# A four-in-one graph network on one core: chunk-innermost source one-hots, 64-column blocks of h and reaction sums, and one register load a unit

## What was changed

The source one-hots of a turn are laid out with the chunk innermost (`ohs[lane, chunk]`) and compared from two bf16 operands: a constant `lanes4` and a bf16 copy of the window's source indices, `src_b`. TensorE loads its weights from them at a stride of four. The first source one-hots of a window are made before the last products of the window ahead are added, and the transposes of a window's records move behind its second turn on TensorE, their copy behind its fourth on ScalarE.

Blocks of `h3` and of the reaction's sums lie 64 columns apart instead of 48, so that one table serves both (the sums then take four PSUM banks of eight blocks and are reduced in four pieces); the relation layers' sums double the target block's entry for their 128 columns. Both tables of a unit lie side by side, and one load of 25 registers a unit replaces loads of 20 and 5, and in the reaction the further one of 20. In the relation layers the load for unit u+1 is issued ahead of the last two matmuls of unit u-1's sums. In the reaction, 0.1 xj + 5 moves from VectorE to ScalarE, while VectorE multiplies.

```diff
@@ -46,6 +46,7 @@
 
 
 KS = 6 * CH + 4
+HCOLS = 64
 UTURNS = 5
 UCH = UTURNS * GRP
 UNITS = TURNS // UTURNS
...
@@ -212,14 +213,16 @@
         same_at = lay2.at
         same = lay2([SLOTS, TILES], BF16)
         ef_in = lay2([3, SLOTS * CH])
-        ef_kept = lay2([SLOTS, CH])
+        ef_kept = nodes[:, T:T + SLOTS * CH].rearrange("p (s c) -> p s c", s=SLOTS)
         stack = lay2([2, SLOTS, KS], BF16)
         windows_at = lay2.at
         recw = lay2([WINS, WCH, 4])
         adj_row = lay2([WINS, WCH], I32)
         typeoh = lay2([WCH, REL], BF16)
         cnt_row = lay2([WINS, WTURNS], I32)
-        ohs = lay2([2, GRP, P], BF16)
+        ohs = lay2([2, P, GRP], BF16)
+        lanes4 = lay2([P, GRP], BF16)
+        src_b = xT[:, 4, 0:WCH // 2].bitcast(BF16)
         ohd = lay2([2, GRP * P], BF16)
         need_i = lay2([2 * NWIN], I32)
         stack_out = nodes[:, 0:T].bitcast(BF16).rearrange("p (k e) -> p k e", k=2)
@@ -339,12 +342,9 @@
         recs = lay([NCH, 4])
         srcT = lay([3, UCH * P], BF16)
         ohsT = lay([2, UCH * P], BF16)
-        h3 = lay([BLOCKS, 3 * CH], BF16)
+        h3 = lay([BLOCKS, HCOLS], BF16)
         hres = lay([BLOCKS, CH])
-        b48_row = lay([NCH], I32)
-        b16_row = lay([NCH], I32)
-        d128_row = lay([TURNS], I32)
-        d48_row = lay([TURNS], I32)
+        unit_cells = lay([UNITS, UCH + UTURNS], I32)
         rel_at = lay.at
         ohe = lay([2, UCH, P])
         spread = lay([2, UCH, HID])
...
@@ -594,8 +594,9 @@
             for k in range(2):
                 sp.wait_ge(S(f"row_out{k}"), 32 * ((TURNS // WTURNS + 1 - k) // 2))
             sp.dma_start(recs.rearrange("p j k -> p (j k)"), grid).then_inc(S("recs_in"), 16)
-            for row, table in ((b48_row, tab_d[1:2, :]), (b16_row, tab_d[2:3, :]), (d128_row, turn_d[1:2, :]), (d48_row, turn_d[2:3, :])):
-                sp.dma_start(row[0:1, :], table).then_inc(S("rel_rows_in"), 16)
+
+            sp.dma_start(unit_cells[0:1, :, 0:UCH], tab_d[1:2, :].rearrange("a (u c) -> a u c", c=UCH)).then_inc(S("rel_rows_in"), 16)
+            sp.dma_start(unit_cells[0:1, :, UCH:], turn_d[1:2, :].rearrange("a (u c) -> a u c", c=UTURNS)).then_inc(S("rel_rows_in"), 16)
 
             def load_row(k, to, u, n, used, lag, sem):
                 if n >= 3:
@@ -809,11 +810,6 @@
 
             def window_products(w):
                 pe.wait_ge(S(f"recw_in{w % WINS}"), 48 * (w // WINS + 1))
-                if w:
-                    pe.wait_ge(S("row_copied"), w)
-                for k in range(2):
-                    mm = pe.transpose(ps[0:WCH, 0, k * P:(k + 1) * P], recw[:, w % WINS, :, k], ident[:, :])
-                mm.then_inc(S("row_turned"), 1)
                 _, cols = nc.values_load_multi_w_load_instructions(
                     cnt_row[0:1, w % WINS, :], engines=[ENG.PE], min_val=0, max_val=(BLOCKS - 1) * REL,
                     skip_runtime_bounds_check_because="the table holds block numbers that the DVE clamps to the last block")
@@ -825,7 +821,7 @@
                     if g >= 3:
                         pe.wait_ge(S("adj_added"), GRP * (g - 2))
                     for k in range(GRP):
-                        mm = pe.matmul(ps[:, bank, k * P:(k + 1) * P], ohs[:, q, k, :], ohd[:, q, k * P:(k + 1) * P],
+                        mm = pe.matmul(ps[:, bank, k * P:(k + 1) * P], ohs[:, q, :, k], ohd[:, q, k * P:(k + 1) * P],
                                        start=True, stop=True)
                     mm.then_inc(S("adj_mm"), 1)
                     if i == 0:
@@ -834,6 +830,12 @@
                         mm = pe.matmul(ps[:, 4, bass.ds(cols[i], REL)], ohd[:, q, k * P:(k + 1) * P],
                                        typeoh[:, i * GRP + k, :], start=False, stop=False, skip_group_check=True)
                     mm.then_inc(S("cnt_mm"), 1)
+                    if i == 1:
+                        if w:
+                            pe.wait_ge(S("row_copied"), w)
+                        for k in range(2):
+                            mm = pe.transpose(ps[0:WCH, 0, k * P:(k + 1) * P], recw[:, w % WINS, :, k], ident[:, :])
+                        mm.then_inc(S("row_turned"), 1)
                     if i and tile_behind(g - 1) is not None:
                         turn_features(tile_behind(g - 1))
 
@@ -1017,10 +1019,14 @@
             sum_group(BLOCKS - 1)
 
 
-            def registers(row, at, n, top):
-                return nc.values_load_multi_w_load_instructions(
-                    row[0:1, at:at + n], engines=[ENG.PE], min_val=0, max_val=top,
+            pe.wait_ge(S("rel_rows_in"), 32)
+
+            def registers(u):
+
+                both = nc.values_load_multi_w_load_instructions(
+                    unit_cells[0:1, u, :], engines=[ENG.PE], min_val=0, max_val=(BLOCKS - 1) * HCOLS,
                     skip_runtime_bounds_check_because="the table holds block numbers that the DVE clamps to the last block")[1]
+                return both[0:UCH], both[UCH:]
 
             def gather(half, bank, rowsT, cols):
                 for c in range(half * SPLIT, (half + 1) * SPLIT):
@@ -1029,18 +1035,16 @@
                 return mm
 
             pe.wait_ge(S("merged"), BLOCKS)
-            pe.wait_ge(S("rel_rows_in"), 64)
             acc = ps[:, 0:7, :].rearrange("p k c -> p (k c)")
             for l in range(2):
                 pe.wait_ge(S("h3_made"), l + 1)
                 for b in range(BLOCKS):
                     pe.matmul(acc[:, b * P:(b + 1) * P], zero_b[:, :], ident_b[:, :], start=True, stop=False, skip_group_check=True)
+                cols, to = registers(0)
                 for u in range(UNITS + 1):
                     n = l * UNITS + u
-                    if u < UNITS:
-                        cols = registers(b48_row, u * UCH, UCH, (BLOCKS - 1) * 3 * CH)
-                    if u:
-                        to = registers(d128_row, (u - 1) * UTURNS, UTURNS, (BLOCKS - 1) * P)
+                    if u == 0:
+                        later, towards = registers(1)
                     for half in range(2):
                         if u < UNITS:
                             if l == 0:
@@ -1054,25 +1058,29 @@
                             pe.wait_ge(S("spread_made"), 2 * (n - 1) + half + 1)
                             pe.wait_ge(S("ohe_widened"), n)
                             for c in range(half * SPLIT, (half + 1) * SPLIT):
-                                mm = pe.matmul(acc[:, bass.ds(to[c // GRP], P)], ohe[:, (n - 1) % 2, c, :], spread[:, (n - 1) % 2, c, :],
+                                mm = pe.matmul(acc[:, bass.ds(into[c // GRP] * 2, P)], ohe[:, (n - 1) % 2, c, :], spread[:, (n - 1) % 2, c, :],
                                                start=False, stop=False, skip_group_check=True)
+                                if c == UCH - 3 and u + 1 < UNITS:
+                                    later, towards = registers(u + 1)
                             if half:
                                 mm.then_inc(S("unit_summed"), 1)
+                    into = to
+                    cols, to = later, towards
                 dense(hid2, HID, small[f"w{l + 1}"][:, :], small[f"b{l + 1}"], CH, (S("rel_in"), l + 1))
                 dense(hs, CH, small[f"r{l + 1}"][:, :], None, CH, (S("rel_in"), l + 1))
                 pe.wait_ge(S("dense_out"), 5 * dense_count[0])
 
 
             pe.wait_ge(S("h3_made"), 3)
-            for k in range(3):
+            for k in range(4):
                 for b in range(4):
                     pe.matmul(ps[:, 4 + k, b * P:(b + 1) * P], zero_b[:, :], ident_b[:, :], start=True, stop=False, skip_group_check=True)
-            sums3 = ps[:, 4:7, :].rearrange("p k c -> p (k c)")
+            sums3 = ps[:, 4:8, :].rearrange("p k c -> p (k c)")
             for u in range(UNITS + 1):
                 if u < UNITS:
                     n = 2 * UNITS + u
-                    cols = registers(b48_row, u * UCH, UCH, (BLOCKS - 1) * 3 * CH)
-                    at = registers(d48_row, u * UTURNS, UTURNS, (BLOCKS - 1) * 3 * CH)
+                    to = cols if u else None
+                    cols, at = registers(u)
                     pe.wait_ge(S(f"srcT_in{n % 3}"), 16 * (n // 3 + 1))
                     if u:
                         pe.wait_ge(S("parts_added"), 4 * u - 2)
@@ -1087,7 +1095,8 @@
                     mm.then_inc(S("gathered"), 1)
                 if u:
                     n = 2 * UNITS + u - 1
-                    to = registers(b16_row, (u - 1) * UCH, UCH, 2 * 512 + (BLOCKS - 1 - 2 * SPLIT) * 3 * CH)
+                    if u == UNITS:
+                        to = cols
                     pe.wait_ge(S("rest_made"), 3 * u)
                     pe.wait_ge(S("ohe_made"), n + 1)
                     for c in range(UCH):
@@ -1176,14 +1185,15 @@
             for t in range(EARLY):
                 copy_features(t)
             for w in range(NWIN):
-                act.wait_ge(S("row_turned"), w + 1)
-                if w >= 2:
```

(64 more changed lines are left out.)

## The program it belongs to

```python
# first: agg = segment_sum(h[row] * norm[:, None], col)      three times
# relation layer, twice:
x_src = x[src]
for r in range(8):
    msg = msg + jnp.where((edge_type == r)[:, None], x_src @ W[r], 0)
cnt = jnp.zeros((n, 8)).at[dst, edge_type].add(1.0)
norm = 1.0 / jnp.maximum(cnt[dst, edge_type], 1.0)
agg = segment_sum(msg * norm[:, None], dst)                 # + x @ root + bias
# reaction:
f = 0.1 + x * (1.0 - x / 5.0) * (x - 1.0)
xi, xj = x[src], x[dst]
msg = edge_vals[:, None] * xi * xj / (5.0 + 0.9 * xi + 0.1 * xj)
f = f + segment_sum(msg, src)
```

## The kernel as it stood

| | |
|---|---|
| time, median of 3 runs | 6228.81 us |
| the profiled execution, time and span | 6229.83 us, 6227.9 us |
| granted TensorE clock, mean | 0.719 of full speed |
| busy over the span | TensorE 66%, its weight load 44%, VectorE 79%, ScalarE 39%, GpSimd 34% |
| adjacency stage, 340 to 1450 us: clock 0.50; busy | TensorE 343.4, VectorE 832.8, ScalarE 828.7, GpSimd 734.7 us |
| first relation layer, 4180 to 4750 us: clock 0.95; busy | TensorE 511.5, VectorE 488.3, ScalarE 363.1 us |
| second relation layer, 4820 to 5390 us: clock 0.95; busy | TensorE 513.7, VectorE 431.7, ScalarE 359.5 us |
| reaction, 5450 to 6220 us: clock 0.50; busy | TensorE 480.3, VectorE 705.4, ScalarE 132.6 us |
| one-hots of 128x2560 bf16 on VectorE, from bf16 | 1490 ns each |

### Profiler output for the unedited kernel

The page is one execution under the profiler, slowest core; times in us unless marked ns, Lnnn a source line. Parts: engine busy times, 40 slices in busy tenths (PEclk is TensorE's granted clock), DMA queues, the critical chain, the costliest instruction groups (busy, mean ns, idle before and its releaser), DMA issues.

```text
span 6227.9 us, 79202 instructions
## 1 busy us (share of the span) xinstructions
PE 4099.9 (66%) x24589; PEld 2748.5 (44%) x24589; DVE 4948.9 (79%) x7870; ACT 2436.9 (39%) x3724; POOL 2107.3 (34%) x1922
## 2 busy tenths in 40 slices
PE   2633333336776888888888855549998999766665
PEld 1422222223334333333333322228887888755555
DVE  8577777774433999999999988988884777499998
ACT  1167777782111233323333221226664666411111
POOL 3677777720001555555555545620000000000000
PEclk6555555557885888888888877779997999755555
DMA  1111111120000111111111111126552222133332
GB/s 40 29 47 29 27 28 27 30 71 2 1 1 12 45 47 47 43 47 47 47 46 44 46 28 27 27 79 176 177 179 76 90 90 92 57 127 129 134 128 95
DMA packets 202993, 391.54 MB, mean 63 GB/s; under 512 B 72643, under 2 KB 117334, under 8 KB 202095
## 3 DMA queue, kind: packets, MB, share of 16 engines
q1 hardware_dynamic: 140895, 364.98, 18.2%
q0 software_dynamic: 61712, 21.50, 2.9%
HBM read 267.74 MB, written 125.06 MB: 63 GB/s over the span
## 4 chain that ended last, share of the span: by engine, by line
PE 39%; DVE 27%; issue 18%; POOL 12%; ACT 3%; DMA 1%; DVEq 0%; SPq 0%; ACTq 0%; POOLq 0%
POOL sorted_d L658 12%; PE ps L1057 10%; PE ps L1027 8%; DVE arena L1725 5%; PE ps L857 5%; PE ps L917 4%; PE ps L1094 3%; PE ps L1003 3%; DVE arena L1747 2%; DVE arena L1736 2%; DVE arena L1597 2%; DVE arena L1754 2%; PE ps L790 1%; DVE arena L1763 1%; DVE arena L1737 1%
## 5 line engine op out<-in xcount | busy, mean ns | idle before, releaser
L668 POOL DMA_INDIRECT arena<-h_tab,arena x808 | 888.8, 1100 | 1364.4 <-DMA h_tab<-nodes 682.4
L917 PE MATMUL ps<-arena,ident 128*128 128x512 f32 x1616 | 910.9, 713 | 108.4 <-DVE arena L1754 108.4
L658 POOL DMA_INDIRECT sorted_d<-arena x808 | 861.1, 1066 | 303.3 <-issue 255.4
L1307 ACT CAST arena<-arena 128x2560 f32<-128x2560 bf16 x150 | 725.5, 4837 | 420.9 <-DVE arena L1866 420.9
L1057 PE MATMUL ps<-arena 128*128 128x128 f32 x6000 | 785.0, 288 | 9.2 <-issue 1.6
L1027 PE MATMUL ps<-arena 128*128 x6000 | 550.1, 205 | 290.7 <-issue 232.5
L1057 PEld LDWEIGHTS ps<-arena 128*128 128x128 f32 x6000 | 730.5, 200 | 23.8 <-issue 13.8
L1597 DVE TENSOR_TENSOR arena<-arena,ps 128x128 f32 x1500 | 429.1, 286 | 246.3 <-PE ps L828 81.0
L1027 PEld LDWEIGHTS ps<-arena 128*128 128x128 bf16 x6000 | 431.5, 105 | 422.8 <-issue 332.2
L1725 DVE TENSOR_TENSOR arena<-ps,arena 128x1024 f32<-128x1024 f32 (+1 forms) x504 | 574.1, 1187 | 32.1 <-PE ps L898 16.7
L828 PE MATMUL ps<-arena 128*128 128x128 bf16 x1500 | 229.0, 308 | 504.2 <-DVE arena L1576 441.7
(11 more groups left out here) (378 smaller groups left out, 6616.1 us busy)
## 6 DMA issues: line engine op xcount, KB each, us to landing
arena<-rows_d SPq DMA_DIRECT2D x150, 640.0 KB, 5.1
arena<-onehots_d SPq DMA_DIRECT2D x150, 640.0 KB, 3.9
onehots_d<-arena SPq DMA_DIRECT2D x75, 640.0 KB
comb_d<-arena SPq DMA_DIRECT2D x101, 384.0 KB, 2.8
feat_d<-nodes SPq DMA_DIRECT2D x101, 200.0 KB
arena<-feat_d SPq DMA_DIRECT2D x101, 200.0 KB
arena<-h_tab,arena POOLq DMA_INDIRECT x983, 2.7
sorted_d<-arena POOLq DMA_INDIRECT x808
```

The lines of the kernel that those rows point to most:

```text
L658: g.indirect_dma_start(sorted_d, bass.IndirectOffsetOnAxis(idx[:, c:c + 1], axis=0), rec[:, s, t, :], None).then_inc(S(f"scattered{t % 2}" ...
L668: g.indirect_dma_start(hsrc[:, t % 3, s, :], None, h_tab[0], bass.IndirectOffsetOnAxis(from_i[:, c:c + 1], axis=0)).then_inc(S(f"hsrc_in{t ...
L917: mm = pe.matmul(ps[:, 4, :], ident[:, :], terms[:, t % 2, slot, :], start=slot == 0, stop=slot == SLOTS - 1)
L1307: a.copy(ohe[:, n % 2, :, :], ohe_b[:, n % 2, :, :].rearrange("p e c -> p c e")).then_inc(S("ohe_widened"), 1)
```

## Expected

TensorE was taken to bound the relation layers, VectorE the reaction's unit, and GpSimd's scatters the adjacency windows. Gains of 70 + 60 + 20 = 150 us gave 6079 us, 8 times in 10 within 6030 to 6135.

## On the chip

New time over old: 1.0966, so slower.

The changed kernel takes 6832.16 us (median of 4 runs, 6828.81 to 6833.4) against 6230.11 us before: 1.0966 times as long, 95% interval [1.0952, 1.098], 602 us slower where 6079 us, 151 us less, were forecast.

What follows compares the result with a forecast made beforehand.

Steps and rivals of the forecast that it cites:

- One load of 25 registers in place of 20 and 5: Relation layers: one load placed two matmuls early removes most of TensorE's register-load gap, 35 us in each layer, 70 together.
- Without its second load: Reaction: TensorE gets ahead of VectorE, whose wait for rows nearly vanishes; scaling moves to ScalarE; 60 us less.
- The scatters were taken to set the pace of the windows: Adjacency: GpSimd's scatters run until 1303 us unchanged, so only what lies behind the last one shrinks, 20 us.
- the 370 forecast: Adjacency: the 697 ns one-hot takes about 370 ns all in bf16, 8 us less in each window of 25 turns.
- The strongest way to the slower side: Scatters slowed 80 us in all, strided weight loads dearer, layers' gap only moved: about 6250 us; chance of slower 0.03.

## Review

### Why the time rose by 602 us where 151 us less were forecast

**The cause.** The forecast was 6079 us and the kernel took 6832.16. The change packed a unit's 25 block numbers into rows of 100 bytes. A load of 25 registers on TensorE's sequencer takes 1.87 us where its row starts at a multiple of 16 bytes and 5.90 us where it does not, and three rows in four do not. With the rows padded to 28 words, 112 bytes, and everything else as changed, the loads take 1.87 us whichever row they read, and the kernel 6007.45 us instead of 6832.16. With the kernel before left alone but its tables moved by four bytes, its loads of 20 registers go from 1.36 to 4.74 us and the kernel from 6228.34 to 7639.6 us (one run). So the start of the row alone takes the loss away in the one kernel and makes one in the other.

**How a load of 5.9 us becomes lost time.** TensorE's matmuls go on during a load only as far as they were already handed over. In the changed kernel this is to be seen in each unit: the load starts, the matmuls ahead of it (sixteen records in the trace, two to a matmul) last 2.0 us more, then TensorE stands still until the load ends, about 4 us in the second layer and 6 us in the first, where a load takes 7.96 us. With padded rows those matmuls last 1.7 us beyond the start of the load of 1.87 us, and a gap of 0.2 us is left. TensorE was the engine to wait for in both layers, so that the gap lengthened each slow unit (from the start of its load to that of the next, to about 12 us in the second layer, against 6.7 for the fast fourth one), and three of four units of a layer were slow. Beside the gap the granted clock fell: 0.79 and 0.81 of full speed in the two layers with the slow loads, against 0.96 before and 1.00 with padded rows, the mean of stretches at 1.2 and at 2.4 GHz; the same matmuls keep TensorE busy for 565 us in the second layer instead of 500 before and 478 with padded rows. The two parts account for the layers' loss: TensorE's idle time grew by 287 and 173 us over the kernel before, and its busy time by 40 and 66 us, together the 327 and 240 us. The Trainium skill tells of such losses on its page "TensorE: Matmul & The Clock Gate", in the section "HAM oscillation — how this bites in real kernels": pauses of TensorE in a loop that bring its clock down again and again. The trace agrees, with 0.81 where the pauses are and 1.00 where they are gone.

In the reaction TensorE had slack beside VectorE. The slow loads used it up: when such a load starts, the matmuls ahead of it end within 0.2 us, so that in three units of four TensorE stood still for 5.9 us ahead of the unit's gathers. VectorE waited for the gathered rows, which ScalarE copies; in the kernel before, then in the changed one (us in total, times, longest us):

```profile
DVE arena L1936 <- ACT arena L1321: 34.3, 53, 1.1
```
```profile
DVE arena L1952 <- ACT arena L1331: 149.6, 55, 2.9
```

The wait grew by 115 us and VectorE's own work fell by 18 us, and the stretch rose from 757 to 853 us; with padded rows it takes 706 us.

**Step by step.** The forecast added up three gains and named a way to the slower side.

- One load of 25 registers in place of 20 and 5, placed two matmuls early, was to remove most of the layers' gap of 0.6 us a unit, 35 us less in each layer. This is the step that failed: the layers took 327 and 240 us more. It put the cost of the new load at nearly nothing without reading how long a load takes or where its row lies; three loads in four took 5.90 us and more. With the rows padded the step holds, and is then too small: the layers lose 52 and 50 us, since besides the gap the clock rises from 0.96 to 1.00 and TensorE's busy time falls by 25 and 21 us. The early place was no part of that gain: with the rows padded and the load at the head of the unit, the second layer took 487 us instead of 500.
- Without its second load TensorE was to be ahead of VectorE in the reaction, 60 us less. This failed with the same slow loads: as built the stretch was 97 us longer. With padded rows the mechanism is as forecast: VectorE's waits for gathered rows, 34 us before, are gone, VectorE's busy time is 18 us less and the stretch 51 us shorter.
- The scatters were taken to set the pace of the windows, so that the adjacency would gain only 20 us. It gained 71 us, and the wait was read wrong. In every window of the kernel before, SyncE, which issues the transfers, issued the window's load 0.35 us after it had read how many scatters that load needs, so that no window waited for a scatter; in its stream the load stands behind the stores of the features that are prepared in the window ahead. Only the last window of the changed kernel waited for scatters, about 9 us. The bf16 one-hot took 426 ns and not the 370 forecast, but 266 ns less in each of 375 turns is 100 us of VectorE's time, and a window now takes 68.8 us instead of 73.5 (mean of the first fourteen). The page "VectorE: DVE Perf Modes" of the Trainium skill puts a two-operand operation with all operands in bf16 at twice the rate of one in fp32, in the section "The perf-mode tier table"; the trace has 692 ns against 426 for 512 elements, less than twice at this size.
- The strongest way to the slower side was to be scatters slowed by the bf16 one-hots, with the layers' gap moved between the last matmuls at its old size, about 6250 us. The scatters' mean fell from 1066 to 1044 ns. The gap did move there, but it grew from 0.6 us to 4 to 6 us in three units of four, and nothing in the forecast had room for that.

**It could have been read before.** The kernel before holds the same load in its adjacency stage: 25 registers a window, from two rows that lie 100 bytes apart. Its row in the trace of the kernel before:

```profile
L817 PEldq TENSOR_LOAD <-arena x15: 1863/2068/5937, 351.5 to 1380.8; - x15
```

Taken one by one, the loads alternate between 1.87 and 5.92 us, one row and the other. TensorE is busy for less than a third of that stage, and there the slow loads did not stand out.

**What is left open.** Unaligned loads took about 2.1 us more in the first layer than in the second (7.96 against 5.90 us for 25 registers, 6.90 against 4.74 for 20); those of 5 registers took 1.23 us in both, and aligned ones of any size took the same in both. The first layer moves more data (109 against 61 GB/s in the changed kernel), but no run parted that from what else differs between the layers. The 71 us of the adjacency stage were read from the traces of the whole change and not from a run of that part alone: the bf16 one-hots, the first one-hots made earlier and the transposes moved back came together there.

### What to carry to other kernels

When a kernel reads block numbers into registers, start each row at a multiple of 16 bytes, also if that pads it: three unused words in each row were worth 825 us of 6832 here. When a change packs tables more tightly to save loads, look up the loads' own rows in the trace first, on the sequencer and not among the matmuls, and compare their shortest and longest; two values far apart say that something other than the number of registers sets the time. A pause on the engine that bounds a loop costs more than itself when the clock falls with it.

### What the runs showed of the hardware

| registers in the load | row starts at a multiple of 16 bytes | it does not |
|---|---|---|
| 5 | 0.587 us | 1.24 us |
| 20 | 1.36 us | 4.74 us |
| 25 | 1.87 us | 5.90 us |

(Medians of the reaction and the second layer; the kernel before, the changed one, and the kernel before with its tables four bytes further on.) Unaligned, a load fits 0.07 us and 0.233 us for each register: (4.74 - 1.24) / 15 = 0.233 and (5.90 - 4.74) / 5 = 0.232. Aligned, the time does not go by the register, (1.36 - 0.587) / 15 = 0.05 us but (1.87 - 1.36) / 5 = 0.10 us. It goes by groups of four begun, which are 2, 5 and 7: (1.36 - 0.587) / 3 = 0.258 and (1.87 - 1.36) / 2 = 0.255 us a group, with the same 0.07 us ahead. That would fit a load that fetches four words at once from an aligned row and one word at a time from any other; this is worked out from the six durations, and no run looked at the accesses themselves. A start at 8 past a multiple of 16 is as slow as one at 4 or 12: 5.91 us at each of the three in the second layer. The Trainium skill, on "Runtime: NRT & Kernel Launch", section "Instruction fetch mechanics", has about 200 ns a register for a `TENSOR_LOAD` even in bulk. The loads here, from SBUF, are near it where they are unaligned, at 0.233 us, and well under it where they are aligned, at 1.87 / 25 = 0.075 us; there the measurement decides.
